# Swapping which scores get two PSUM slots, a new order of work in quarter steps, and pipelines without engine loops

### What is the reference?

```python
# layer 0: causal attention, 16 heads of 8, with a bias of 6 line coordinates per head
std_logits = jnp.einsum('bhid,bhjd->bhij', q, k) * dh ** (-0.5)
plucker_bias = jnp.einsum('bhic,bhjc->bhij', lines_h, Jlines)
logits = std_logits + plucker_bias * plucker_scale[None, :, None, None]
attn = jax.nn.softmax(jnp.where(causal, -jnp.inf, logits), axis=-1)
out = jnp.einsum('bhij,bhjd->bhid', attn, v) ... @ Wout + bout
# and a quantized matmul of its input (int8 weights, a scale per token)
# layer 1: causal attention over a latent of 64 (16 query heads, one key and value head of 8)
att = jnp.einsum('bthd,bsd->bhts', q, k) * scale      # causal softmax, values, @ Wc_proj
# and a stack of depth 2: local attention (8 heads of 64, windows of 64), then a gated FFN
```

### What was edited?

Natural scores now use the four banks of `nat`, in two slots, and transposed scores the two banks of `t_ps`, in one. A call of `scores` therefore waits until all but the latest natural unit is reduced (`QUERY_AHEAD` 1) and until the transposed unit just before it is exponentiated (`KEY_AHEAD` 0). `query_unit` counts the chunks down, so the widest unit is issued first and the narrowest last. Each step of the causal pipeline is cut into four segments, and layer 0's and layer 1's pieces are issued by turns, a segment of each; the lists of all engines are laid out anew, with other pieces of work between successive units. Layer 1's tile passes through its stages in fewer steps than before (its `tokens_T` at 1, was 2; `scores` at 2, was 3; `add_out` at 5, was 7), layer 0's `add_out` comes at step 6 (was 7), and layer 1 begins one step later (`SECOND`). The loops of the four later stages are written out in full on all engines. No computation is added or removed.

The core of the diff (the lists of the other engines are changed in the same manner):

```diff
@@ -31,6 +31,8 @@
 DEPTH = 4
 QDEPTH = 6
 LAG = 2
+SEGS = 4
+LATEST = 8
 ONE = DH + 6
 HW = DH + 1
 NL = 6
@@ -64,7 +66,7 @@
 
         NCONST = 19
         NSETUP = 7
-        SECOND = NB + 0
+        SECOND = NB + 1
 
 
 
@@ -112,7 +114,7 @@
         t_ps = ctx.enter_context(nc.psum_tensor("t_ps", [P, 2, 512], F32))
         bank6, bank7 = (ctx.enter_context(nc.psum_tensor(f"bank{k}", [P, 512], F32)) for k in (6, 7))
         bank4, bank5 = t_ps[:, 0], t_ps[:, 1]
-        query_ps, key_ps = t_ps, nat
+        query_ps, key_ps = nat, t_ps
 
 
         ident = sb("ident", [P, P])
@@ -248,13 +250,8 @@
 
             def on(i):
                 return tuple(0 <= i + s < NB for s in (1, 0, -1, -2))
-            for i in range(-1, 2):
+            for i in range(-1, NB + 2):
                 step(i, i % 2, on(i))
-            with eng.Fori(2, NB - 3, 2) as i:
-                step(i, 0, on(2))
-                step(i + 1, 1, on(2))
-            for i in range(NB - 2, NB + 2):
-                step(i, i % 2, on(i))
 
 
 
@@ -264,11 +261,12 @@
         def causal_pipeline(eng, parts):
 
 
-            for g in range(-1, SECOND + NB + 9):
-                for layer, part in enumerate(parts):
-                    i = g - SECOND * layer
-                    if i >= -1:
-                        part(i, lambda s: 0 <= i - s < NB)
+            for g in range(-1, SECOND + NB + LATEST):
+                for seg in range(SEGS):
+                    for layer, part in enumerate(parts):
+                        i = g - SECOND * layer
+                        if i >= -1:
+                            part(i, seg, lambda s: 0 <= i - s < NB)
 
         def key_chunk(jc):
 
@@ -276,19 +274,19 @@
 
         def query_unit(u):
 
-            return u // 2, u % 2
+            return NC - 1 - u // 2, u % 2
 
         def key_unit(u):
 
             return NC - 1 - query_unit(u)[0], 1 - u % 2
 
-        QUERY_AHEAD, KEY_AHEAD = 0, 1
+        QUERY_AHEAD, KEY_AHEAD = 1, 0
 
         def query_bank(r):
-            return query_ps[:, r % 2]
+            return query_ps[:, r]
 
         def key_bank(r):
-            return key_ps[:, r]
+            return key_ps[:, r % 2]
...
@@ -861,59 +875,65 @@
                               skip_group_check=True)
                 last.then_inc(S("q_ps"), 1)
 
-            def step(i, on):
+            def step(i, seg, on):
                 def do(what, s, *args):
                     if what is scores:
                         if on(s) or on(s + LAG):
                             scores(*args, base + i - s, on(s), on(s + LAG))
                     elif on(s):
                         what(*args, base + i - s, (base + i - s) % DEPTH)
-                if layer == 0:
+                if (layer, seg) == (0, 0):
+                    do(scores, 4, 6)
+                    do(keys_T, 3, 0)
+                    do(values, 6, 2)
                     do(scores, 4, 7)
-                    do(queries_T, 3, 1)
-                    do(values, 6, 0)
-                    do(keys_T, 3, 0)
-                    do(values, 6, 1)
-                    do(values, 6, 2)
                     do(keys_T, 3, 1)
                     do(values, 6, 3)
                     do(scores, 3, 0)
+                elif (layer, seg) == (0, 1):
+                    do(part_T, 6)
                     do(tokens_T, 1)
-                    do(part_T, 6)
                     do(scores, 3, 1)
-                    do(scores, 3, 2)
                     do(heads_out_T, 6)
                     do(heads, 1)
+                elif (layer, seg) == (0, 2):
+                    do(scores, 3, 2)
+                    do(project, 6)
+                    do(line_points, 1)
                     do(scores, 3, 3)
+                    do(values_of, 1)
+                    do(values, 5, 0)
+                elif (layer, seg) == (0, 3):
                     do(scores, 3, 4)
-                    do(line_points, 1)
+                    do(queries_T, 2, 0)
                     do(scores, 3, 5)
-                    do(values_of, 1)
-                    do(scores, 3, 6)
-                    do(project, 6)
-                    do(queries_T, 2, 0)
-                else:
-                    do(latent, 3)
-                    do(part_T, 7)
-                    do(scores, 4, 4)
-                    do(latent_kv_K, 3)
-                    do(latent_kv_V, 3)
-                    do(scores, 4, 5)
-                    do(latent_q, 3, 0)
-                    do(heads_out_T, 7)
-                    do(scores, 4, 6)
-                    do(project, 7)
-                    do(latent_q, 3, 1)
-                    do(scores, 4, 7)
-                    do(values, 6, 0)
-                    do(values, 6, 1)
-                    do(scores, 3, 0)
-                    do(values, 6, 2)
-                    do(scores, 3, 1)
-                    do(tokens_T, 2)
-                    do(scores, 3, 2)
-                    do(values, 6, 3)
-                    do(scores, 3, 3)
+                    do(queries_T, 2, 1)
+                    do(values, 5, 1)
+                elif (layer, seg) == (1, 0):
+                    do(values, 5, 2)
+                    do(values, 5, 3)
+                    do(scores, 2, 0)
+                    do(part_T, 5)
+                    do(tokens_T, 1)
+                    do(scores, 2, 1)
+                elif (layer, seg) == (1, 1):
+                    do(heads_out_T, 5)
+                    do(latent, 1)
+                    do(scores, 2, 2)
+                    do(project, 5)
+                    do(latent_kv_K, 1)
+                elif (layer, seg) == (1, 2):
+                    do(scores, 2, 3)
+                    do(latent_kv_V, 1)
+                    do(values, 4, 0)
+                    do(scores, 2, 4)
+                    do(latent_q, 1, 0)
+                elif (layer, seg) == (1, 3):
+                    do(scores, 2, 5)
+                    do(values, 4, 1)
+                    do(scores, 2, 6)
+                    do(latent_q, 1, 1)
+                    do(scores, 2, 7)
             return step
...
@@ -1150,7 +1170,7 @@
                 qs, p0 = key_chunk(jc)
                 p0 += 4 * qs * kp
                 nc.scalar.activation(pT[:, n % 2, p0:p0 + 4 * qs].rearrange("p (r s) -> p r s", r=2),
-                                     key_ps[:, 2 * kp:2 * kp + 2, 0:2 * qs], ACT.Exp).then_inc(S("e"), 1)
+                                     key_ps[:, :, 0:2 * qs], ACT.Exp).then_inc(S("e"), 1)
...
@@ -1396,7 +1422,7 @@
                 c, rp = query_unit(u)
                 keys = QC * (c + 1)
                 v.tensor_reduce(negmax[:, 2 * rp:2 * rp + 2, :, c],
-                                query_ps[:, :, 0:2 * keys].rearrange("p r (k s) -> p r k s", k=2), axis=AX,
+                                query_ps[:, 2 * rp:2 * rp + 2, 0:2 * keys].rearrange("p r (k s) -> p r k s", k=2), axis=AX,
                                 op=ALU.max, negate=True).then_inc(S("max"), 1)
...
```

More of the change, by code:

```diff
@@ L342, in store @@
                 sp.dma_start(tile_of(x1_d if layer == 0 else x2_d, i), res[:, m]).then_inc(S("stored"), 16)
-            def step(i, on):
+            def step(i, seg, on):
                 def at_stage(s):
                     return i - s, base + i - s, (base + i - s) % DEPTH
[L347 to L356, removed]
+                if (layer, seg) == (0, 0):
+                    if on(4):
+                        maxima_in(*at_stage(4)[1:])
+                elif (layer, seg) == (0, 1):
+                    if on(4):
+                        load_again(*at_stage(4))
+                elif (layer, seg) == (0, 2):
+                    if on(-1):
+                        load(*at_stage(-1))
+                    if on(6):
+                        store(*at_stage(6))
+                elif (layer, seg) == (1, 0):
+                    if on(5):
+                        load_again(*at_stage(5))
+                elif (layer, seg) == (1, 1):
+                    if on(3):
+                        maxima_in(*at_stage(3)[1:])
+                elif (layer, seg) == (1, 2):
+                    if on(-1):
+                        load(*at_stage(-1))
+                    if on(5):
+                        store(*at_stage(5))
+                elif (layer, seg) == (1, 3):
+                    if on(0):
+                        xn_out(*at_stage(0))
             return step
@@ L552, in do @@
                         what(*args, base + i - s, (base + i - s) % DEPTH)
-                if layer == 0:
+                if (layer, seg) == (0, 0):
+                    do(rstd_of, 0)
+                    do(residual_b, 5)
                     do(line_norms, 2)
+                elif (layer, seg) == (0, 3):
+                    do(key_lines, 2)
+                    do(residual_a, 4)
                     do(line_differences, 1)
-                    do(residual_a, 4)
-                    do(residual_b, 4)
-                    do(rstd_of, 0)
                     do(line_squares, 1)
-                    do(key_lines, 2)
```

(81 more changed lines are left out.)

### What does the profiler show before the change?

How to read it: one execution, slowest core, us unless ns; L and a number is a source line. 1 busy time by engine, 2 the same in 40 slices (tenths; PEclk the granted TensorE clock), 3 DMA queues, 4 the chain that set the end, 5 groups by cost and what they waited for, 6 DMA issues and landing times. The chain is left out here.

```text
span 2968.2 us, 105350 instructions
## 1 busy us (share of the span) xinstructions
PE 2607.9 (88%) x42498; PEld 1795.9 (61%) x42498; DVE 1810.8 (61%) x3986; ACT 1642.6 (55%) x3364; POOL 1268.0 (43%) x941
## 2 busy tenths in 40 slices
PE   4888888888899999997899999997969999999798
PEld 3555555555455555554666666666746666666577
DVE  3566666664245555552677777765747777777566
ACT  1345445453245544543677777773337777777533
POOL 4334444342000000000677777762336777666344
PEclk9999999998689999998999999998989999999899
DMA  1000000000011111111111111112321111111143
GB/s 35 13 25 25 20 25 19 25 23 20 13 30 33 32 36 35 34 27 49 32 36 36 37 36 37 36 32 60 86 67 39 36 36 36 36 36 36 31 110 105
DMA packets 233790, 112.38 MB, mean 38 GB/s; under 512 B 90768, under 2 KB 223952, under 8 KB 233488
## 3 DMA queue, kind: packets, MB, share of 16 engines
q1 hardware_dynamic: 216080, 99.53, 12.8%
q10 hardware_dynamic: 17408, 8.39, 1.0%
HBM read 60.41 MB, written 29.36 MB: 30 GB/s over the span
## 5 line engine op out<-in xcount | busy, mean ns | idle before, releaser
L1398 DVE TENSOR_REDUCE negmax<-t_ps 128x4 f32<-128x256 f32 (+3 forms) x512 | 422.9, 826 | 507.5 <-PE t_ps L684 507.5
L1152 ACT ACTIVATE pT<-nat 128x256 f32<-128x256 f32 (+3 forms) x512 | 357.6, 705 | 262.0 <-PE nat L691 256.0
L577 POOL TENSOR_TENSOR rot<-rot 128x512 f32<-128x512 f32 x256 | 323.6, 1275 | 351.7 <-DVE rot L1594 344.8
L684 PE MATMUL t_ps<-kT,qT 32*64 32x64 f32 (+1 forms) x8192 | 435.9, 324 | 2.2 <-issue 2.2
L691 PE MATMUL nat<-qT,kT 32*64 32x64 f32 (+1 forms) x8192 | 424.0, 316 | 0.1
L1277 ACT ACTIVATE wprobs<-nat,wbias,q_rn 128x128 f32<-128x128 f32 x1024 | 371.2, 476 | 4.7 <-DVE wbias L1621 4.7
L684 PEld LDWEIGHTS t_ps<-kT,qT 32*64 32x64 f32 x8192 | 256.9, 138 | 67.4 <-issue 14.6
L514 POOL TENSOR_TENSOR rstd<-vare,neg_half 128x2 f32<-128x2 f32 x64 | 45.0, 703 | 578.3 <-DVE vare L1448 578.3
L677 PE MATMUL t_ps<-tri,ident_bf 64*64 64x128 bf16 x2048 | 161.8, 232 | 140.0 <-DVE negmax L1398 113.5
L691 PEld LDWEIGHTS nat<-qT,kT 32*64 32x64 f32 x8192 | 250.7, 134 | 6.9 <-issue 3.3
L677 PEld LDWEIGHTS t_ps<-tri,ident_bf 64*64 64x64 bf16 x2048 | 82.6, 107 | 265.2 <-issue 263.2
(11 more groups left out here) (164 smaller groups left out, 5858.5 us busy)
## 6 DMA issues: line engine op xcount, KB each, us to landing
wv<-wv SPq DMA_DIRECT2D x128, 130.0 KB, 2.3
hx<-h_d SPq DMA_DIRECT2D x96, 128.0 KB, 2.3
x_d<-res SPq DMA_DIRECT2D x64, 128.0 KB, 2.1
h_d<-hy SPq DMA_DIRECT2D x64, 128.0 KB, 1.8
hs<-h_d SPq DMA_DIRECT2D x96, 64.0 KB
xt<-in_x SPq DMA_DIRECT2D x32, 128.0 KB, 2.1
xr<-in_x SPq DMA_DIRECT2D x32, 128.0 KB
qT<-negmax_T SPq DMA_DIRECT2D x256, 4.0 KB
```

Of the source, the lines that this page charges most:

```text
L577: tt(rot[:, t, a], rot[:, t, a], rot2[:, t, a], ALU.add).then_inc(S(f"c_rs{t}{a}"), 1)
L684: return mm(query_bank(r)[QC * j:QC * j + QC, keys * k:keys * k + keys], qT[W * r:W * r + W, n % QDEPTH, g, QC * c:QC * c + QC], kT[W * r: ...
L1152: nc.scalar.activation(pT[:, n % 2, p0:p0 + 4 * qs].rearrange("p (r s) -> p r s", r=2), key_ps[:, 2 * kp:2 * kp + 2, 0:2 * qs], ACT.Exp).t ...
L1398: v.tensor_reduce(negmax[:, 2 * rp:2 * rp + 2, :, c], query_ps[:, :, 0:2 * keys].rearrange("p r (k s) -> p r k s", k=2), axis=AX, op=ALU.m ...
```

### What were the times without the change?

| | before |
|---|---|
| median of 3 runs | 2973.15 us (2966.7 to 2977.43) |
| the profiled execution | 2970.02 us |
| its span | 2968.2 us |
| TensorE (PE) matmuls busy | 2607.9 us, 88% |
| VectorE (DVE) busy | 1810.8 us, 61% |
| ScalarE (ACT) busy | 1642.6 us, 55% |
| GpSimd (POOL) busy | 1268.0 us, 43% |

### What did the forecast say?

The prediction took TensorE's instruction stream to bound the kernel, the gain being time it waits or runs slowly. Terms: 2973 - 45 (layer 0) - 10 (layer 1) - 15 (handover) - 10 (loops, last step) = 2893 us, range 2810 to 2965 us.

### Did it help?

Faster: a run takes 3.6% less time than it did.

The kernel after takes 2864.36 us (2854.01 to 2869.02), the kernel before 2970.91 us: a ratio of 0.9635, with a 95% interval of 0.9601 to 0.9668. It is 107 us, or 3.6%, faster.

A forecast was written before the change was run, and what follows sets the result against it.

The forecast's parts named there:

- What bounds layer 0: In layer 0, nearly all of PE's gap is one wait, for the reduction of the unit just before: 85.4 us.
- The size of layer 0: Layer 0 comes near 93% busy, 135 us in place of 150: about -55 us, taken as 45 for remaining exponential waits.
- The slots alone would win little.: In exchange for the reduction wait, the transposed unit must be exponentiated, 705 ns against 826 ns, so slots alone win little.
- Every call of scores has other matmuls behind it, which should cover most of it.: In the new order, other matmuls behind each call of scores cover most of the wait for the exponential; no separate size.
- Layer 1: In layer 1, the change gives perhaps 10 of the 26 us of waits for reductions.
- The loops and the last step: One step less at the end and the written-out loops: about -10 us, since PE idles only 5% in the window stage.
- The way to the other side: Half the 512 exponentials waited 0.5 us each behind ScalarE copies, plus slower handover: about 3010 us; slower has chance 0.13.
- The handover: Between the layers, slow clock loses some 69 us; shorter layer 1 stages against one more step of distance: -15 us.

### Why was the prediction right in its total and wrong in several of its terms?

The forecast was 2893 us in a range of 2810 to 2965 us, and the kernel took 2864.36 us. The main cause of the measured outcome is the second slot for natural scores together with a new order of work in which ScalarE's exponentials come early enough for a single transposed slot: it moves the end of layer 0 forward by 70 us. The rest, some 35 to 40 us, is the writing out of the engine loops. That the total came out within 29 us of the forecast is in part luck: layer 0 and the loops gave 55 us more than was counted, and layer 1 and the handover 26 us less.

- What bounds layer 0. The forecast said that nearly all of layer 0's gap is the wait for the reduction of the unit just before. That held: 85.4 us of it before, none after.
- The size of layer 0. The forecast took 45 us, from PE coming to 93% busy with some waits for exponentials left. PE came to 95% (142.7 of 150 us, 125.2 before), the remaining waits are some 30 us, of which 22 are at calls that wait for an exponential and 8.5 at the first call of a tile, for the copy of its keys. Layer 0 ended 69.6 us earlier. The mechanism was right and the term too small, in part by arithmetic: 15 of 150 us are a tenth, and a tenth of the 615 us is 61, not the 55 that was written.
- "The slots alone would win little." This step failed, and by sign. I had compared the lengths of the two operations, 705 ns against 826 ns, as though an engine took up the awaited operation as soon as its operand was there. It takes it up when its list comes to it. With the new slots alone in the old kernel it took 3186.18 us, 211 us more than before: PE waited up to 2.2 us for exponentials that stood behind copies which themselves waited for PE. Nearly all of the loss was in layer 1, where the clock fell too, to 0.83 from 1000 to 1100 us against 1.00 before.
- "Every call of scores has other matmuls behind it, which should cover most of it." For the exponentials this held. It is not the order's doing alone: with the new order and the old slots the kernel took 2990.69 us, 126 us more than after. Layer 0 had 59.8 us of waits for reductions again, and in layer 1 the widest reduction stands behind a division that waits for PE, which cost PE pauses of about 2.3 us, one a step in the steps looked at, and with them a clock of 0.91 to 0.93. The order and the slots, as they are written, each lose without the other; an order laid out for the old slots was not tried.
- Layer 1. The forecast gave it 10 of its 26 us of waits. Its steady rate rose from 2417 to 2446 matmuls in 100 us, about 1%. The 26.2 us of waits for reductions are gone, but from 650 to 1350 us after PE waited 24.2 us at the heads of calls of scores where no releaser shows (21.9 us before, from 690 to 1400) and 7.1 us for exponentials, and the end of layer 1 became slower (below).
- The loops and the last step, forecast at -10 us because PE idles only 5% in the window stage. This term was too small. The four later stages took 40 us less, and with the loops put back on all engines 35.8 us more again. The 5% were the right place to look, but the price had to be taken per step: some 0.3 us in each, in about 130 steps. With the loop on VectorE alone 14 us came back; which engine has the rest was not tried.
- The way to the other side, 128 us of waits for exponentials that stand behind copies of ScalarE, did not come about in this kernel, whose waits of this kind are some 22 us in layer 0 and at most some 35 us from 650 to 1350 us. It is what happens with the new slots alone.
- The handover, forecast at -15 us, with a shorter layer 1 against one more step of distance. Layer 1 and the handover together took 729.0 us instead of 727.8, and with the same attention code 719.4 us (loops put back on all engines) and 733.3 us (on VectorE alone), so nothing of the 25 us for both shows beyond this scatter. The lists show that the two cancel: layer 1's first tile is transposed at step 34 (2 + 32 before, 1 + 33 after) and has its first scores at step 35 in both kernels. Nor can they be had apart: that transposition waits until the last keys of layer 0 are copied out, which PE itself transposes at step 34; at the old distance it would stand at step 33, ahead of them. This is read from the lists and was not tried. The slow clock was not removed either. The windows view (length, busy time and instructions of PE, PEld, DVE, ACT, POOL, granted clock, DMA share, GB/s), before, at the handover and at the end of layer 1:

```profile
740.00:760.00 20.00, 15.37 (x160) 9.38 (x164) 4.16 (x13) 5.32 (x9) 0.71 (x1) 0.50 0.07 21
...
1360.00:1380.00 20.00, 19.74 (x432) 12.17 (x434) 3.68 (x9) 10.28 (x17) 0.00 (x0) 0.98 0.06 17
```

And after:

```profile
660.00:680.00 20.00, 20.00 (x162) 9.73 (x160) 5.07 (x9) 4.21 (x6) 1.45 (x2) 0.50 0.05 15
...
1280.00:1300.00 20.00, 18.03 (x228) 10.39 (x231) 1.27 (x4) 5.21 (x9) 0.00 (x0) 0.56 0.06 15
1300.00:1320.00 20.00, 17.00 (x202) 9.56 (x194) 0.66 (x2) 5.45 (x9) 0.00 (x0) 0.50 0.05 15
```

The first line of each is the handover, at 1.2 GHz (0.50) both times with some 160 matmuls in 20 us. The others are the end of layer 1: before, it ran its last full stretch at 0.98 and fell to 0.79 only in the 20 us behind it; after, it ran at 0.50 to 0.56. A slow end of this kind can take back part of what the shorter layer 1 can give; how much was not measured, and why the clock fell earlier there was not tried.

### What carries over to other kernels?

A slot of PSUM that is taken from one consumer and given to another is not priced by the lengths of the two operations: look at what stands ahead of each in its engine's list, and whether that waits for the very engine that the slot holds up. Change slots and order together, and test each alone; here the order alone, even with the loops written out, was 0.6% slower than the kernel before, the slots alone 7.1% slower, and both together, with the loops kept, 2.5% faster. Where an engine's answer is waited for once in every step, a loop on that engine can cost in each step although the busy shares show hardly any room.

### What did the runs show of the hardware?

A loop on VectorE delays its answer to TensorE: in the window stage the idle time ahead of the awaited sum is 1.38 us in a loop and 1.19 us written out, in every step, with only that engine's loop changed. Writing the code out in full cost nothing that could be seen: the instruction queues of the DMA moved 5.55 and 0.93 MB instead of 3.96 and 0.49 MB, and the window stage's PE is busy in 96.8 of 100 us (94.9 before). A stage that ends can fall to 1.2 GHz while PE still counts as 85 to 90% busy: from 1280 to 1320 us after, 430 matmuls took 40 us at 0.50 to 0.56, where 978 would stand at the steady 2446 in 100 us. Half the clock alone would leave about 489 (an estimate). A pause of 2.29 us was followed by 0.50 in the next 2 us, and one of 2.30 us a step later by 1.00, in the kernel with the old slots in the new order; the length of a pause alone does not tell.
